# A recommendation tower on one core: a tenth table looked up by TensorE, with the order of work around it changed

## The chip, the cores and the metric

The kernel runs on one core of a Trainium2 chip. The metric is the device time of one execution in microseconds (us), the median of the runs shown. Three runs of the kernel before took 116.45, 115.41 and 117.24 us: a median of 116.45.

## The reference

512 samples, each with 128 dense features and 26 ids, one id for each table. Tables have rows of 128 float32 values; 18 are small (1,000 or 1,250 rows), the others have 12,500 or 125,000. The work, cut to what matters:

```python
e = stack([tbl_f[ids[:, f]] for f in range(26)], axis=1)            # 512 x 26 x 128
combined = concatenate([dense[:, None, :], e], axis=1)              # 512 x 27 x 128
interactions = einsum('bnd,bmd->bnm', combined, combined)
flat = interactions[:, TRIU_I, TRIU_J]                              # 351 pairs of each sample
h = concatenate([dense, flat, dense], axis=1)                       # 512 x 607
h = maximum(h @ W_top1 + b_top1, 0.0)                               # 512 columns
h = maximum(h @ W_top2 + b_top2, 0.0)                               # 256 columns
y = h @ W_top3                                                      # 512 x 1
```

## The kernel before

**Two ways to fetch rows.** Nine tables (`LOOKUP` and `LAST`, all of 1,000 rows) are loaded whole by SP's queue and looked up by TensorE. The other 17 are gathered row by row by GpSimd, one indirect DMA of 128 rows for each table and each tile of 128 samples: 4 tiles x 17 = 68 gathers, in six groups (`gather_groups`) of 4, 4, 4, 3, 1 and 1 tables.

**A lookup.** A table lies in SBUF as 125 partitions x 8 chunks of 128 values. `spread_ids` (L344) copies the table's 512 ids to all partitions by a matmul into PSUM (`want`). VectorE compares them with the row numbers in two halves of 3 chunks each (`hot`, L502), ScalarE makes the last 2 chunks of the one-hot with Abs and Relu (L579, L586). The table itself is cut into a high part, a cast by ScalarE (`part` 0, L584), and a low part, table minus high part by VectorE in one instruction (`part` 1, L506). `lookup` (L349) then multiplies: 8 chunks by the high part, the spread of the ids for the lookup three later, 8 chunks by the low part. ScalarE copies the 512 columns out (L591). One-hots and parts lie in rings of three, tables in a ring of five: SP's `load_table` waits until the table five before has been subtracted (L275). VectorE's `build` for a lookup waits for the spread ids, for ScalarE's `apart`, for the ring, and before the subtraction for the high part.

**Tiles.** For each tile of 128 samples, gathered groups are transposed by TensorE into one of two PSUM banks (`group`, L379) and copied out by VectorE or ScalarE (L260); a bank is free when the use two before has been copied. `gram` makes the 27 x 27 products in four quarters (L395). VectorE's `samples_to_rows` (L529) brings them into rows in nine transposes (`zf`); TensorE's `zt` (L406) transposes those, ScalarE copies (L264), and layer 1 (L427, after a part from the dense features, L419), layer 2 (L443) and layer 3 (L452) follow with ReLUs on both VectorE and ScalarE.

**Order.** `steps` writes out by hand the order of TensorE's work; VectorE and ScalarE walk the same list and do their part of it. In the list before: nine lookups with the groups of tile 0 among them, after the last the dense inputs and the bias columns, then tile by tile `gram` with layer 1 of the tile before between its quarters and, behind the last quarter, layer 2, dense part and layer 3 of it, then `zt`. The gathers of tile t + 2 wait until the same group of tile t has been transposed (L309).

SP issues the loads in this order: `idx`, `ids_i`, table 0, dense inputs, biases, the other tables, the weights. TensorE warms up with five matmuls of the identity before the first spread.

## Time and profile before

| | |
|---|---|
| median of 3 runs | 116.45 us (115.41 to 117.24) |
| profiled execution | 116.66 us, span 113.7 us |
| granted TensorE clock, mean | 0.969 |
| TensorE matmuls busy | 97.3 us (86%), 1,481 |
| VectorE busy | 63.3 us (56%) |
| ScalarE busy | 53.5 us (47%) |
| GpSimd busy | 70.6 us (62%) |
| chain that ended last, by engine | TensorE 58%, GpSimd 20%, issue 9%, VectorE 4%, ScalarE 3%, DMA 2% |

The span is what the profiler saw of the program on the core; the profiled execution's time is 2.96 us longer. All times in the rows are us from the span's start unless marked ns. Matmuls are pipelined and their ends are modelled: a group's busy time reaches a little into the next group's start, so costs are better read from one start to the next. `x8` counts passes; a matmul with float32 operands shows two. The granted clock is 1.00 at 2.4 GHz and 0.50 at 1.2 GHz.

### The profile page before, as it was taken

The page shows a single profiled execution, that of the slowest core. Times are in us where ns is not written, and L with a number is a line of the kernel's source. Part 1 is how long each engine was busy: PE and PEld are TensorE (multiplying, and loading weights), DVE is VectorE, ACT ScalarE, POOL GpSimd, SP SyncE. Part 2 cuts the span into 40 slices and gives each one's busy share as a digit, 9 for nine tenths or more (in the row PEclk, how much of TensorE's full clock was granted, in tenths as well). Part 3 has the DMA queues.
Part 4 walks back from the last instruction along what each step waited for, and adds up shares of the span by engine and source line. Part 5 has one row for each costly group of instructions (what it writes and reads, how often), then busy time and mean ns, then how long its engine had stood idle before and what let it go on. Part 6 is the DMA issues. An engine that isn't in the chain of part 4 may idle for free.

```text
span 113.7 us, 3368 instructions
## 1 busy us (share of the span) xinstructions
PE 97.3 (86%) x1481; PEld 77.6 (68%) x1481; DVE 63.3 (56%) x91; ACT 53.5 (47%) x83; POOL 70.6 (62%) x75
## 2 busy tenths in 40 slices
PE   4949999999959999958995999869997935999792
PEld 4626767768636888846873888738896814997780
DVE  5399999999999999641264221811026230036110
ACT  4199999999996693642116003150221402012121
POOL 2777778788787786877777776777777660000000
PEclk9999999999999999996799999999999999599999
DMA  2999999999996111112211222122222110000000
GB/s 41 249 272 232 235 256 242 239 222 249 262 230 187 50 49 46 46 46 58 63 52 46 72 56 53 46 68 53 52 62 53 52 46 23 6 6 0 0 0 1
DMA packets 5876, 11.44 MB, mean 101 GB/s; under 512 B 1973, under 2 KB 3005, under 8 KB 5862
## 3 DMA queue, kind: packets, MB, share of 16 engines
q1 hardware_dynamic: 3686, 6.77, 24.6%
q0 software_dynamic: 2176, 4.46, 16.0%
q8 instruction: 11, 0.18, 0.6%
q14 instruction: 3, 0.02, 0.1%
HBM read 11.23 MB, written 0.00 MB: 99 GB/s over the span
## 4 chain that ended last, share of the span: by engine, by line
PE 58%; POOL 20%; issue 9%; DVE 4%; ACT 3%; DMA 2%; POOLq 1%; ACTq 0%
PE mm_ps L358 32%; POOL emb L311 20%; PE gram_ps L395 6%; PE tr_ps L379 6%; PE mm_ps L427 5%; DVE zf L529 2%; PE mm_ps L321 2%; DMA emb<-in_tbl,idx 2%; PE gram_ps L348 2%; PE l_ps L443 2%; PE l_ps L348 2%; ACT apart L579 1%; POOLq L125 1%; PE l_ps L452 1%; DVE x_all L511 1%
## 5 line engine op out<-in xcount | busy, mean ns | idle before, releaser
L311 POOL DMA_INDIRECT emb<-in_tbl,idx x68 | 69.8, 1026 | 22.1 <-issue 19.8
L358 PE MATMUL mm_ps<-hot_ring,part_ring 125*128 125x512 f32 x144 | 37.7, 412 | 1.4 <-ACT part_ring L584 1.4
L358 PEld LDWEIGHTS mm_ps<-hot_ring,part_ring 125*128 125x128 f32 x144 | 27.1, 195 | 9.0 <-ACT part_ring L584 2.2
L529 DVE STREAM_TRANSPOSE zf<-gram_ps 128x96 f32<-128x96 f32 x36 | 10.2, 283 | 17.6 <-PE gram_ps L395 16.5
L379 PE MATMUL tr_ps<-ident,emb 128*128 128x128 f32 x68 | 12.4, 296 | 7.6 <-DMA emb<-in_tbl,idx 3.3
L502 DVE TENSOR_TENSOR hot_ring<-gram_ps,row 125x1536 fp32r<-125x1536 f32 x10 | 17.1, 1750 | 1.4 <-PE l_ps L348 1.3
L260 ACT COPY x_all<-tr_ps 128x128 f32<-128x128 f32 (+2 forms) x16 | 8.4, 545 | 15.3 <-PE tr_ps L379 15.2
L379 PEld LDWEIGHTS tr_ps<-ident,emb 128*128 128x128 f32 x68 | 8.1, 146 | 10.6 <-issue 5.7
L395 PE MATMUL gram_ps<-x_all 128*32 128x27 f32 x1024 | 14.3, 201 | 1.2 <-ACT x_all L260 1.0
L395 PEld LDWEIGHTS gram_ps<-x_all 128*32 128x32 f32 x1024 | 12.0, 117 | 4.4 <-issue 1.7
L427 PE MATMUL mm_ps<-zt,w1z 126*128 126x128 f32 x96 | 13.8, 300 | 0.6 <-ACT zt L264 0.6
L591 ACT COPY x_all<-mm_ps 128x512 f32<-128x512 f32 x9 | 10.8, 1202 | 6.3 <-PE mm_ps L358 6.2
L502 DVE TENSOR_TENSOR hot_ring<-l_ps,row 125x1536 fp32r<-125x1536 f32 x8 | 13.6, 1747 | 0.0
L427 PEld LDWEIGHTS mm_ps<-zt,w1z 126*128 126x128 f32 x96 | 12.5, 209 | 1.0 <-ACT zt L264 0.8
L260 DVE COPY x_all<-tr_ps 128x512 f32<-128x512 f32 (+1 forms) x8 | 5.1, 640 | 11.8 <-PE tr_ps L379 11.8
L506 DVE TENSOR_TENSOR part_ring<-table_ring,part_ring 125x1024 fp32r<-125x1024 f32 x9 | 10.9, 1213 | 0.0
L608 ACT ACTIVATE h<-mm_ps,cols 128x128 f32<-128x128 f32 x8 | 2.5, 364 | 17.5 <-PE mm_ps L427 17.5
L586 ACT ACTIVATE hot_ring<-apart 125x1024 fp32r<-125x1024 f32 x9 | 9.7, 1078 | 0.0
L584 ACT CAST part_ring<-table_ring 125x1024 fp32r<-125x1024 f32 x9 | 9.5, 1060 | 0.0
L443 PE MATMUL l_ps<-h,w 128*128 128x128 f32 x64 | 8.1, 280 | 0.0
L536 DVE TENSOR_SCALAR h<-mm_ps,cols 128x128 f32<-128x128 f32 x8 | 2.4, 347 | 10.2 <-PE mm_ps L427 10.2
L443 PEld LDWEIGHTS l_ps<-h,w 128*128 128x128 f32 x64 | 7.5, 192 | 0.1
(39 smaller groups left out, 53.5 us busy)
## 6 DMA issues: line engine op xcount, KB each, us to landing
table_ring<-in_tbl SPq DMA_DIRECT2D x9, 448.0 KB
emb<-in_tbl,idx POOLq DMA_INDIRECT x68, 3.1
...
table_ring<-in_tbl SPq DMA_DIRECT2D x9, 52.0 KB
...
```

Source lines behind the costliest of these rows:

```text
L260: return copy(xt[:, t * P:(t + 1) * P, f:f + n], tr_ps[tr_use("group", t, g) % 2][:, 0:n * P].rearrange("p (f s) -> p s f", f=n))
L311: nc.gpsimd.indirect_dma_start(out=emb[:, t % 2, COL[f], :], out_offset=None, in_=tables[f], in_offset=bass.IndirectOffsetOnAxis(ap=idx[:, ...
L358: last = nc.tensor.matmul(mm_ps[o % 2][:, 0:B], part(o, k)[:, c * D:(c + 1) * D], hot(o, c, c + 1), start=(c == 0 and k == 0), stop=(c == ...
L379: last = nc.tensor.transpose(tr_ps[u % 2][:, i * P:(i + 1) * P], emb[:, t % 2, COL[f], :], ident[:])
L395: last = nc.tensor.matmul(gram_ps[j * QUAD:(j + 1) * QUAD, i * QUAD:i * QUAD + N], x_all[:, s * N:s * N + QUAD], xt[:, s, :], start=True, ...
L427: last = nc.tensor.matmul(layer1_ps(m), w1z[:, k, m * P:(m + 1) * P], zt[:, k, :], start=False, stop=(k == NCH - 1), skip_group_check=True)
L443: last = nc.tensor.matmul(layer2_ps(m), w2[:, k, m * P:(m + 1) * P], h1[:, k, :], start=(k == 0), stop=(k == K1 - 1))
L502: nc.vector.tensor_tensor(hot(o, lo, hi), want(o)[0:RP, :].unsqueeze(1).to_broadcast(shape), row[0:RP, k, lo:hi].unsqueeze(2).to_broadcast ...
L506: nc.vector.tensor_tensor(part(o, 1), table(o), part(o, 0).bitcast(F32), ALU.subtract).then_inc(s_part1, 1)
L529: nc.vector.transpose(zf[:, :, end - QUAD:end], gram[:, c:c + NCH, :]).then_inc(s_zf, 1)
L586: nc.scalar.activation(hot(o, c, c + BY_ACT), apart[:], ACT.Relu, bias=1.0, scale=-1.0).then_inc(s_hot_act, 1)
L591: nc.scalar.copy(xt[:, :, LOADED[o] + 1], mm_ps[o % 2][:, 0:B]).then_inc(s_lcopy, 1)
```

## The change

- Table 11 joins `LOOKUP`, and table 18 (1,250 rows, 10 chunks) becomes `LAST`: ten lookups. 16 tables are left to gather, in five groups of 4, 4, 4, 3 and 1: 64 gathers.
- The subtraction of the low part is cut in two halves, the order on VectorE is comparison, half, comparison, half, and TensorE waits for each half. For lookup 0 both comparisons come first, and VectorE waits only for the first copy of the spread ids (`s_want0`). The last lookup's comparisons cover 4 chunks each.
- `ids_i` is loaded through ScalarE's queue, so SP's table loads move up by one issue.
- Groups of tile 0 are transposed after lookups 4 to 7 and 9 (before: after 2 to 5 and 7); ScalarE copies the first four, VectorE the fifth. The dense inputs are transposed after lookup 8 of 0 to 9.
- `w1_sum` and the bias columns come behind the first group of tile 1. The dense part is cut in halves; in tile 0 they lie between the quarters of `gram`.
- Layer 2 is cut in halves. For tiles 1 and 2 of layers 1 and 2, three of layer 1's four column blocks lie between the groups behind `zt`, the fourth and both halves of layer 2 between the next tile's `gram` quarters. Layer 3 comes behind the next tile's `zt`.

The diff, cut to its core:

```diff
--- before.py
+++ after.py
@@ -20,8 +20,8 @@
 ACT = mybir.ActivationFunctionType
 
 P = 128
-LOOKUP = [0, 16, 17, 19, 20, 21, 25, 5]
-LAST = 11
+LOOKUP = [0, 16, 17, 19, 20, 21, 25, 5, 11]
+LAST = 18
 ROWS_A_CHUNK = 125
 BANK = 512
 QUAD = 32
@@ -55,12 +55,12 @@
 def steps(lookups):
 
     after_lookup = {
-        2: [("group", 0, 0)],
-        3: [("group", 0, 1)],
-        4: [("group", 0, 2)],
-        5: [("group", 0, 3)],
-        7: [("group", 0, 4), ("group", 0, 5)],
-        8: [("inputs", 0, 0), ("inputs", 0, 1)],
+        4: [("group", 0, 0)],
+        5: [("group", 0, 1)],
+        6: [("group", 0, 2)],
+        7: [("group", 0, 3)],
+        8: [("inputs", 0, 0)],
+        9: [("group", 0, 4)],
     }
     order = []
     for o in range(lookups):
@@ -70,21 +70,31 @@
     def gram(t, *between):
         return [step for q in range(4) for step in [("gram", t, q)] + list(between[q])]
 
-    def half(t, h):
-        return [("layer1", t, 2 * h), ("layer1", t, 2 * h + 1)]
+    def layer1(t, *which):
+        return [("layer1", t, m) for m in which]
+
+    def layer2(t, *which):
+        return [("layer2", t, h) for h in which]
+
+    def dense(t, *which):
+        return [("dense", t, h) for h in which]
 
     def groups(t, *which):
         return [("group", t, g) for g in which]
 
-    def behind(t):
-        return [("layer2", t - 1, 0), ("layer2", t - 1, 1), ("dense", t, 0), ("layer3", t - 1, 0)]
-
-    order += groups(1, 0) + gram(0, groups(1, 1), groups(1, 2), groups(1, 3), [("dense", 0, 0)])
-    order += groups(1, 4, 5) + groups(2, 0) + [("zt", 0, 0)] + groups(2, 1)
-    order += gram(1, half(0, 0), half(0, 1), groups(2, 2), behind(1)) + [("zt", 1, 0)] + groups(2, 3, 4, 5)
-    order += gram(2, half(1, 0), half(1, 1), groups(3, 0), behind(2)) + [("zt", 2, 0)] + groups(3, 1, 2)
-    order += half(2, 0) + groups(3, 3, 4, 5) + gram(3, half(2, 1), [], [], behind(3)) + [("zt", 3, 0)]
-    return order + half(3, 0) + half(3, 1) + [("layer2", 3, 0), ("layer2", 3, 1), ("layer3", 3, 0)]
+    order += groups(1, 0) + [("w1_sum", 0, 0), ("inputs", 0, 1)]
+    order += gram(0, groups(1, 1), dense(0, 0), dense(0, 1), groups(1, 2, 3, 4)) + [("zt", 0, 0)]
+    order += gram(1, layer1(0, 0, 1), layer1(0, 2, 3), groups(2, 0), layer2(0, 0, 1) + dense(1, 0, 1))
+
+    def between(t):
+
+        return ([("zt", t, 0), ("layer3", t - 1, 0)] + groups(t + 1, 1, 2) + layer1(t, 0) + groups(t + 1, 3)
+                + layer1(t, 1) + groups(t + 1, 4) + layer1(t, 2))
+
+    order += between(1)
+    order += gram(2, layer1(1, 3), layer2(1, 0), layer2(1, 1), dense(2, 0, 1) + groups(3, 0)) + between(2)
+    order += gram(3, layer1(2, 3), layer2(2, 0), layer2(2, 1), dense(3, 0, 1) + [("zt", 3, 0), ("layer3", 2, 0)])
+    return order + layer1(3, 0, 1, 2, 3) + layer2(3, 0, 1) + [("layer3", 3, 0)]
 
 
 def build(nc, dense, ids, lookup_ids, tables, W1, W1_pairs, b1, W2, b2, W3, out):
@@ -116,10 +126,10 @@
     STEPS = steps(NL)
 
     uses = [step for step in STEPS if step[0] in ("inputs", "group", "zt")]
-    BY_V = [("inputs", 0, 0)] + [("group", t, g) for t, g in ((0, 0), (0, 2), (1, 1), (1, 3), (2, 1), (2, 3), (3, 1), (3, 3))]
+    BY_V = [("inputs", 0, 0)] + [("group", t, g) for t, g in ((0, 4), (1, 1), (2, 1), (2, 3), (3, 1), (3, 3))]
     COPIED_BY = ["V" if use in BY_V else "A" for use in uses]
     NC = K1 + K2 + K2
...
@@ -242,6 +253,10 @@
             by_dve = RCH[o] - BY_ACT
             return [0, by_dve // 2, by_dve]
 
+        def half_cut(o):
+
+            return [0, RCH[o] // 2 * D, RCH[o] * D]
+
         def want(o):
 
             return [gram_ps[:, 0:BANK], gram_ps[:, BANK:2 * BANK], l2_ps[0][:], l2_ps[1][:]][o % 4]
@@ -272,12 +287,11 @@
 
             def load_table(o):
                 if o >= TABLES:
-                    sp.wait_ge(s_part1, o - TABLES + 1)
+                    sp.wait_ge(s_part1, 2 * (o - TABLES + 1))
                 rows = tables[LOADED[o]].rearrange("(p c) d -> p (c d)", c=RCH[o])
                 sp.dma_start(table(o)[0:full, :], rows[0:full]).then_inc(s_table[o], 16)
                 sp.dma_start(table(o)[full:RP, :], rows[full:RP]).then_inc(s_table[o], 16)
 
-            sp.dma_start(ids_i[:], lookup_ids).then_inc(s_ids, 16)
             load_table(0)
             sp.dma_start(dense_sb[:], dense.rearrange("(t p) d -> p t d", p=P)).then_inc(s_dense, 16)
             sp.dma_start(small[0:K1, :], b1.rearrange("(k p) -> k p", p=P)).then_inc(s_small, 16)
@@ -350,11 +364,14 @@
             def lookup(o):
                 if o >= 2:
                     pe.wait_ge(s_lcopy, o - 1)
-                for k, made in enumerate((s_part0, s_part1)):
-                    pe.wait_ge(made, o + 1)
+                for k in range(2):
                     for c in range(RCH[o]):
                         if k == 0:
+                            if c == 0:
+                                pe.wait_ge(s_part0, o + 1)
                             one_hot_made(o, c)
+                        elif c * D in half_cut(o):
+                            pe.wait_ge(s_part1, 2 * o + 1 + half_cut(o).index(c * D))
                         last = nc.tensor.matmul(mm_ps[o % 2][:, 0:B], part(o, k)[:, c * D:(c + 1) * D],
                                                 hot(o, c, c + 1), start=(c == 0 and k == 0),
                                                 stop=(c == RCH[o] - 1 and k == 1))
@@ -407,15 +424,16 @@
                                                ident[:])
                 last.then_inc(s_tr, 1)
 
-            def layer1_dense(t):
-                if t == 0:
+            def layer1_dense(t, h):
+                if t == 0 and h == 0:
                     pe.wait_ge(s_w1sum, 1)
                     tr_copied(tr_use("inputs", 0, 0))
                     pe.wait_ge(s_lcopy, NL)
-                else:
+                elif t > 0 and h == 0:
                     pe.wait_ge(s_h1v, 2 * t)
+                elif t > 0:
                     pe.wait_ge(s_h1a, 2 * t)
-                for m in range(K1):
+                for m in range(h * K1 // 2, (h + 1) * K1 // 2):
                     nc.tensor.matmul(layer1_ps(m), w1a[:, m * P:(m + 1) * P], dense_t[:, t * P:(t + 1) * P],
                                      start=(m % (K1 // 2) == 0), stop=False, skip_group_check=True)
 
@@ -429,19 +447,19 @@
                 if m % (K1 // 2) == 1:
                     last.then_inc(s_l1, 1)
 
-            def layer2(t):
-                if t == 0:
+            def layer2(t, h):
+                if h == 0 and t == 0:
                     pe.wait_ge(s_w2, 16)
-                else:
+                elif h == 0:
                     pe.wait_ge(s_y, t)
                     pe.wait_ge(s_h2a, t)
-                early, late = range(K1 // 2), range(K1 // 2, K1)
-                order = [(k, m) for k in early for m in range(K2)] + [(k, m) for m in range(K2) for k in late]
+                first = range(K1 // 2)
+                order = [(k, m) for k in first for m in range(K2)] if h == 0 else [(k + K1 // 2, m) for m in range(K2) for k in first]
                 for k, m in order:
                     if m == 0:
-                        pe.wait_ge(s_h1v if k in early else s_h1a, 2 * t + k % (K1 // 2) + 1)
+                        pe.wait_ge(s_h1v if h == 0 else s_h1a, 2 * t + k % (K1 // 2) + 1)
                     last = nc.tensor.matmul(layer2_ps(m), w2[:, k, m * P:(m + 1) * P], h1[:, k, :],
-                                            start=(k == 0), stop=(k == K1 - 1))
+                                            start=(k == 0), stop=(k == K1 - 1), skip_group_check=True)
                     if k == K1 - 1:
                         last.then_inc(s_l2, 1)
 
...
@@ -454,7 +472,7 @@
                 last.then_inc(s_l3, 1)
 
             warm()
-            spread_ids(0, want(0))
+            spread_ids(0, want(0)).then_inc(s_want0, 1)
             spread_ids(0, want(3)).then_inc(s_want, 1)
             for o in (1, 2):
                 spread_ids(o, want(o)).then_inc(s_want, 1)
@@ -490,20 +508,37 @@
                 nc.vector.tensor_copy(ids_r[:], ids_i[:]).then_inc(s_ids_r, 1)
                 dve.wait_ge(s_row, 1)
 
+            def compare(o, i):
+                k, lo, hi = KINDS.index(RCH[o]), hot_cut(o)[i], hot_cut(o)[i + 1]
+                shape = [RP, hi - lo, B]
+                nc.vector.tensor_tensor(hot(o, lo, hi), want(o)[0:RP, :].unsqueeze(1).to_broadcast(shape),
+                                        row[0:RP, k, lo:hi].unsqueeze(2).to_broadcast(shape),
+                                        ALU.is_equal).then_inc(s_hot, 1)
+
+            def second_part(o, i):
+                lo, hi = half_cut(o)[i], half_cut(o)[i + 1]
+                if i == 0:
+                    dve.wait_ge(s_part0, o + 1)
+                nc.vector.tensor_tensor(part(o, 1)[:, lo:hi], table(o)[:, lo:hi], part(o, 0)[:, lo:hi].bitcast(F32),
+                                        ALU.subtract).then_inc(s_part1, 1)
+
             def build(o):
+
+                if o == 0:
+                    dve.wait_ge(s_want0, 1)
+                    compare(o, 0)
+                    compare(o, 1)
+                    second_part(o, 0)
+                    second_part(o, 1)
+                    return
                 dve.wait_ge(s_want, o + 1)
-                if o > 0:
-                    dve.wait_ge(s_apart, BY_ACT * (o + 1))
+                dve.wait_ge(s_apart, BY_ACT * (o + 1))
                 if o >= RING:
                     dve.wait_ge(s_look, o - RING + 1)
-                k, cuts = KINDS.index(RCH[o]), hot_cut(o)
-                for lo, hi in zip(cuts, cuts[1:]):
-                    shape = [RP, hi - lo, B]
-                    nc.vector.tensor_tensor(hot(o, lo, hi), want(o)[0:RP, :].unsqueeze(1).to_broadcast(shape),
-                                            row[0:RP, k, lo:hi].unsqueeze(2).to_broadcast(shape),
-                                            ALU.is_equal).then_inc(s_hot, 1)
-                dve.wait_ge(s_part0, o + 1)
-                nc.vector.tensor_tensor(part(o, 1), table(o), part(o, 0).bitcast(F32), ALU.subtract).then_inc(s_part1, 1)
+                compare(o, 0)
+                second_part(o, 0)
+                compare(o, 1)
+                second_part(o, 1)
 
             def inputs_copy():
                 u = tr_use("inputs", 0, 0)
@@ -555,7 +590,7 @@
                     build(i + RING)
                 elif what == "inputs" and i == 0:
                     inputs_copy()
-                elif what == "lookup" and i == NL - 1:
+                elif what == "w1_sum":
                     w1_sum()
                 elif what == "group" and tr_copied_by("V", what, t, i):
                     group_copy(t, i)
...
@@ -620,6 +655,7 @@
                 act.wait_ge(s_l3, t + 1)
                 nc.scalar.copy(y[0:1, t * P:(t + 1) * P], layer3_ps()).then_inc(s_y, 1)
 
+            act.dma_start(ids_i[:], lookup_ids).then_inc(s_ids, 16)
             for o in range(RING):
                 build(o)
             for what, t, i in STEPS:
```

## Rows read from the trace of the kernel before

**Rows 1.** Chain that ended last: start us, us, what (the last gather's landing)

```profile
92.28 2.47 DMA emb<-in_tbl,idx
```

**Rows 2.** Timeline of TensorE, lookup stage: start us, busy us, engine, line, operation, operands

```profile
3.99 0.79 PE L348 MATMUL gram_ps<-ids_r,pick 9*128 9x512 f32 x1
...
7.49 3.73 PE L358 MATMUL mm_ps<-hot_ring,part_ring 125*128 125x512 f32 x8 [1.44 <-ACT part_ring L584]
...
11.56 3.92 PE L358 MATMUL mm_ps<-hot_ring,part_ring 125*128 125x512 f32 x16
15.42 0.50 PE L348 MATMUL gram_ps<-ids_r,pick 9*128 9x512 f32 x1
15.85 3.92 PE L358 MATMUL mm_ps<-hot_ring,part_ring 125*128 125x512 f32 x16
...
22.08 0.60 PE L379 MATMUL tr_ps<-ident,emb 128*128 128x128 f32 x4
22.43 2.08 PE L358 MATMUL mm_ps<-hot_ring,part_ring 125*128 125x512 f32 x8
```

**Rows 3.** Timeline of VectorE, the first lookups

```profile
5.24 3.42 DVE L502 TENSOR_TENSOR hot_ring<-gram_ps,row 125x1536 fp32r<-125x1536 f32 x2 [1.29 <-PE l_ps L348]
...
9.86 3.42 DVE L502 TENSOR_TENSOR hot_ring<-gram_ps,row 125x1536 fp32r<-125x1536 f32 x2
13.20 1.21 DVE L506 TENSOR_TENSOR part_ring<-table_ring,part_ring 125x1024 fp32r<-125x1024 f32 x1
14.33 3.41 DVE L502 TENSOR_TENSOR hot_ring<-l_ps,row 125x1536 fp32r<-125x1536 f32 x2
```

**Rows 4.** Timeline of GpSimd, two gathers

```profile
13.41 1.82 POOL L311 DMA_INDIRECT emb<-in_tbl,idx  x1 [0.30 <-issue]
15.54 0.94 POOL L311 DMA_INDIRECT emb<-in_tbl,idx  x1 [0.30 <-issue]
```

**Rows 5.** Timeline of TensorE, tiles 0 and 1

```profile
51.75 0.89 PE L379 MATMUL tr_ps<-ident,emb 128*128 128x128 f32 x4 [1.72 <-DVE dense_t L512]
...
58.26 1.13 PE L419 MATMUL mm_ps<-dense_t,w1a 128*128 128x128 f32 x8
...
61.31 0.52 PE L406 MATMUL tr_ps<-ident,zf 128*126 128x128 f32 x3 [0.42 <-DVE zf L529]
...
62.99 1.00 PE L395 MATMUL gram_ps<-x_all 128*32 128x27 f32 x64
63.91 1.60 PE L427 MATMUL mm_ps<-zt,w1z 126*128 126x128 f32 x12
...
70.30 2.05 PE L443 MATMUL l_ps<-h,w 128*128 128x128 f32 x16
72.18 1.06 PE L419 MATMUL mm_ps<-dense_t,w1a 128*128 128x128 f32 x8
...
74.30 0.55 PE L406 MATMUL tr_ps<-ident,zf 128*126 128x128 f32 x3
```

**Rows 6.** TensorE by stretches: from:to, length, busy us (count), granted clock, DMA share, GB/s

```profile
52.00:55.30 3.30, 3.30 (x122) 0.50 0.20 50
59.20:62.40 3.20, 1.58 (x11) 1.00 0.17 44
74.30:88.03 13.73, 12.13 (x321) 1.00 0.22 55
91.20:96.30 5.10, 1.88 (x69) 1.00 0.15 39
```

**Rows 7.** Costliest groups of the page: busy us, mean ns, then idle before

```profile
L591 ACT COPY x_all<-mm_ps 128x512 f32<-128x512 f32 x9 | 10.8, 1202 | 6.3 <-PE mm_ps L358 6.2
```

**Rows 8.** Timeline of TensorE, tile 3 and the tail

```profile
96.31 2.93 PE L427 MATMUL mm_ps<-zt,w1z 126*128 126x128 f32 x12
99.16 2.04 PE L395 MATMUL gram_ps<-x_all 128*32 128x27 f32 x192
...
104.89 0.55 PE L406 MATMUL tr_ps<-ident,zf 128*126 128x128 f32 x3
```

11 lines of the change are left out of this document (6 added, 5 removed).

## The prediction

> **What bounds the kernel now.** I read the chain of work that ended last first. It runs back from the last copy through tile 3's arithmetic to the landing of the last gather at 94.75 us (92.28 + 2.47) [rows 1], and from there back through GpSimd's gathers, one behind the other. So the end is set by 68 gathers plus an 18 us tail on TensorE. I read TensorE next, because a gather that goes away helps only if TensorE isn't just behind. In the lookup stage its rows follow one another without idle time [rows 2]; then its busy time by stretches: from 74.30 to 88.03 it is busy 12.13 of 13.73 us [rows 6]: it has no slack before the gathers' end, and idles for long only from 91.2 to 96.3. The reader is to see two bounds that lie close together: the change shortens the one and lengthens the other.
>
> **GpSimd: four gathers fewer, and shorter stalls.** One table less is four gathers less (64 for 68). One costs 0.94 busy and 0.30 issue, 1.25 us: 5.0 us. Some take longer: the one that began at 13.41 took 1.82, ending 0.82 us behind the end of the VectorE subtraction that ran from 13.20 to 14.41 [rows 3, 4]. A gather that starts inside a subtraction seems to wait for its end. Nine of 68 gathers were stretched, by 5.5 us in all. Halved subtractions last about 0.68 us each, so a gather that starts in one waits at most 0.56, on average over all starting points 0.13 per half: 10 x 2 x 0.13 = 2.6 us for 5.5. The last landing moves from 94.75 to 94.75 - 5.0 - 2.9 = 86.9 us; bounds are 89.7 (stretches as now) and 84.3 (none). TensorE will want the last group only at about 93 us (below), so none of this is on the path any more: GpSimd hands the bound over to TensorE, and what counts from here is TensorE's own line.
>
> **Lookup stage on TensorE.** A 1,250-row table is 10 chunks, twice (high and low part): 20 matmuls. Sixteen take 3.86 us (11.56 to 15.42), 0.241 each; a spread of ids 0.43 (15.42 to 15.85); four transposes 0.35 (22.08 to 22.43) [rows 2]. The start at 7.49 doesn't move: it waits for ScalarE's cast, which stands behind two Abs of the second copy of the ids. Then: the first 8 matmuls run to 11.13 (a spread's 0.43 before 11.56); 156 matmuls 37.6; 7 spreads 3.0; 15 transposed tables 1.3; the dense transposes 0.5: 53.5 us, by TensorE alone.
>
> **VectorE in the same stage.** It was never idle from 5.24 on, at 4.47 us a lookup (9.86 to 14.33: two comparisons 3.34, the subtraction 1.13) [rows 3]. The new s_want0 lets it start when the first spread is done: 3.99 + 0.79, so 4.82 for 5.24. Ids through ScalarE's queue are about 0.5 us earlier, but TensorE's warm-up matmuls last until the first spread at 3.99 anyway, so I price that at nothing (hidden behind the warm-up; if that were gone, 0.5 us at most); SP's table loads start 0.5 us earlier, also hidden, since SP waits for VectorE from the sixth table on. A half subtraction has no row. Bounds: 0.565 (half of 1.13, no fixed cost) and 1.13 (no cheaper than a whole). From the two sizes, (1.75 - 1.21) / 512 = 1.05 ns an element, a half is 0.68 long and follows 0.60 after its start; I take 0.60, because the line through both sizes leaves a fixed part of 0.14. A lookup is then 3.34 + 1.20 = 4.54, and the 1,250-row one, with 2,048-column comparisons (2.20) and 640-column halves (0.73), 5.9. VectorE no longer copies groups in this stage: ScalarE does, four of them, each of a bit more than half a lookup copy's time, and it now stands idle for 6.3 us ahead of its lookup copies [rows 7]. Nine at 4.54 from 4.82 is 45.7; the last table's second comparison ends at 45.7 + 2.2 + 0.75 + 2.2 = 50.9. Behind it TensorE still has 6 chunks of the high part and 10 of the low: 16 x 0.241 = 3.9, so 54.8. That is later than 53.5: VectorE decides, and TensorE stands for some 1.2 us in the last lookup. Lookups end at 54.8 (before: 49.3), +5.5.
>
> The Trainium skill, "VectorE: DVE Perf Modes", section on the TRN2 errata, speaks against the halving: an operation from SBUF pays a fixed cost per instruction, about 150 cycles of a 0.96 GHz clock by its count, and it advises against small tiles. By its formula a half is 0.69 us and not 0.68, so its sum would end less than 0.2 us later. The trace agrees in kind, with its fixed part of 0.14 [rows 3].
>
> **From the last lookup to tile 0's zt.** Before, the dense inputs were transposed after all lookups, and the next group waited 1.72 us for VectorE's two copies; the clock then fell to half (0.50 granted from 52.0 to 55.3) [rows 5, 6]. Now the inputs lie under the last lookup, and the dense halves stand between the quarters of gram 0. What is waited for is ScalarE's last lookup copy, 1.2 us [rows 7], so gram 0 starts at 56.1. Four quarters at 0.85 (between the 0.66 and the 0.92 that rows of them show [rows 5, 8]), one group 0.46, eight dense passes 0.96: gram 0 ends at 60.9. Then VectorE writes zf: from the end of gram 0 at 58.26 to zt at 61.31 it was 3.05 [rows 5], so zt 0 is at 63.95. Before it was at 61.31: +2.6. Only 12 transposes, about 1.2 us, lie in that gap.
>
> **Tile 1.** Its quarters, layer 1 of tile 0 and one group are the same work in the same order as before: 62.99 to 70.30, 7.31 us [rows 5]. The zt costs 0.42, then 7.31: 71.7. Layer 2 and dense (1.88 from 70.30 to 72.18, and 0.96) fill most of the 3.2 us until zf is there, a little more than behind gram 0 as VectorE started later: zt 1 at 74.9. Before, layer 3 stood in front of zt and waited for VectorE's ReLU; now zt goes first and layer 3 covers its copy. Before, zt 1 was at 74.30 [rows 5]: 0.6 later now.
>
> **Tile 2.** From zt 1 to zt 2 there were 12.13 us of work [rows 6], with 9 tables transposed; now 16, so +7 x 0.09 = 12.8 by this row. Adding pieces instead: the 7.31 of above with one group in it, layer 2 and dense 2.84, 12 more tables 1.2, zt and layer 3 about 0.9: 12.3. I take 12.4. But only dense and one group (1.4 us) now lie between gram 2's end and zf, which takes 3.25: 1.85 of waiting. zt 2 at 74.9 + 14.25 = 89.15. The last gathers landed 2 us before.
>
> **Tile 3 and tail.** Same work less the group of a next tile (0.44), less 0.7 since gram quarters ran at 0.66 without gathers (192 passes, three quarters, in 1.98 us up to the next row at 101.14 [rows 8]); between the end of gram and zt 2.3 of waiting: 13.55, zt 3 at 102.7. From zt on nothing changes: 104.89 [rows 8] to the span's end was 8.81. 111.5 us.
>
> The profiled execution took 116.66 for a span of 113.7, 2.96 outside; 111.5 + 2.96 = 114.5. Its time stands 0.2 above the median of 116.45, so I set the sums beside the median as they are.
>
> **The clock.** That is without any fall of TensorE's clock. Before, it was at 0.50 (1.2 of 2.4 GHz) twice, for 3.3 us each: once behind 1.72 us of idleness, once behind the wait for the last gathers (1.88 busy of 5.1) [rows 5, 6]. From 96.31 on 12 passes of layer 1 took 2.93 [rows 8]; the same 12 take 1.60 at full clock [rows 5]: a fall costs 1.3 to 1.5, I take 1.4. It did not fall from 59.2 to 62.4, with 1.58 busy of 3.2 [rows 6]. The change removes both places, and makes three gaps of its own: before zt 0 (some 2.1 us in two pieces), zt 2 (1.85), zt 3 (2.3), each as long as the first that tripped it, and none sure to. One fall is my likeliest: 114.5 + 1.4 = 115.9 us.
>
> **Rivals.**
> - No fall, and all gaps are only gaps: 114.5, and 113.6 if the pieces of tile 2 and 3 cost their lower sums. For it: the stretch at 59.2. Against it: three gaps of about 2 us. 0.25.
> - The new gaps trip the clock two or three times: the zt of tiles 0, 2 and 3 wait for VectorE's nine transposes, TensorE restarts at half speed, and layer 1 behind it doubles. 117.3 with two, 118.7 with three: slower than before, from the second fall on. For it: the 1.72 us gap. 0.27.
> - The halved subtraction costs more than the line says (contended reads, waits between halves): at 0.70 for 0.60, 20 halves are 2.0 us, and the last lookup ends at 56.8: 117.9 with one fall. For it: VectorE has no idle time in this stage. Against it: both sizes lie where a constant fixed part puts them. 0.07.
> - The change doesn't unbind the gathers: GpSimd goes on stretched or waits for a transposed group before it can reuse emb, and the last lands after 93. It would have to be 6 us later than my sum; at 95 the end is about as before, 116.5. 0.03.
> - One fall, my forecast: 0.38.
>
> **Numbers.** The range takes in the no-fall case with its lower pieces, 113.6, and nearly three falls, 118.6. About 2% (2.3 us) is what a measurement of this kernel tells from no change. Faster by more than that is below 114.1: about two thirds of the no-fall case and a little of one fall, 0.22. Slower is above 118.8: three falls, or a dear halving with two, 0.14. The rest 0.64. The likeliest case alone spans 114.9 to 116.9.
>
> **What would show it.** VectorE from 4.8 without idleness to about 51.6, halves of 0.68; last gather landed before 88 with no wait of a transpose for it; TensorE waiting for a comparison near 50, lookups done at 54.8; gram 0 at 56.1; idle time of TensorE put down to zf before the zt of tiles 0, 2 and 3; zt 3 at 102.7 plus 1.4 per fall, and the granted clock in those places. A gather on the last chain, lookups ending before 54 or after 56, or a clock that falls nowhere or thrice would make me wrong.

## The result, and the profile after

The changed kernel takes 119.84 us (median of four runs, 119.26 to 121.25); the kernel before took 116.38 beside it. The ratio is 1.031, interval 1.020 to 1.042: **slower**. The forecast was 115.9 us in a range of 113.6 to 118.6. Some executions of a kernel fall into a slower state; the ratios leave them out, and where a median below has a second figure in brackets, it is the median without them (here 119.47).

From the page of the kernel after: the shares of each engine, the granted clock in 40 slices, TensorE's instruction queue (packets, MB, share) and the chain that ended last.

```profile
span 117.7 us, 3412 instructions
...
PE 102.0 (87%) x1498; PEld 82.4 (70%) x1498; DVE 68.1 (58%) x102; ACT 57.9 (49%) x86; POOL 63.9 (54%) x72
...
PEclk9999999999999999999999855999999999999999
...
q8 instruction: 12, 0.20, 0.7%
...
PE 80%; DVE 9%; issue 5%; ACT 3%; POOL 1%; POOLq 0%
```

The chain no longer passes through the gathers: GpSimd had 20% of it before and has 1% now. The bound did move to TensorE, but TensorE's own line is 4.0 us longer than the old chain was (span 117.7 for 113.7). Its busy time grew by 4.7 us, about what the added lookup's 20 passes are, and the gathers' gain is gone.

What TensorE waited for, from its waits (us in total, times, longest):

```profile
PE tr_ps L423 <- DVE zf L564: 5.0, 4, 1.9
PE gram_ps L412 <- issue: 3.5, 3, 1.6
```

The first line was expected: zt behind zf. The second was not. "issue" is time in which the engine waited for nothing that the profile shows, and before, no quarter of `gram` had any.

GpSimd and VectorE did what was forecast. The last gather, and VectorE's first lookups and last table, which answer to [rows 1], [rows 4] and [rows 3]:

```profile
84.48 0.94 POOL L325 DMA_INDIRECT emb<-in_tbl,idx  x1 [0.30 <-issue]
```

```profile
4.75 3.42 DVE L514 TENSOR_TENSOR hot_ring<-gram_ps,row 125x1536 fp32r<-125x1536 f32 x2 [1.84 <-PE gram_ps L362]
...
11.48 0.68 DVE L522 TENSOR_TENSOR part_ring<-table_ring,part_ring 125x512 fp32r<-125x512 f32 x1
12.08 1.75 DVE L514 TENSOR_TENSOR hot_ring<-gram_ps,row 125x1536 fp32r<-125x1536 f32 x1
...
49.14 2.28 DVE L514 TENSOR_TENSOR hot_ring<-gram_ps,row 125x2048 fp32r<-125x2048 f32 x1
```

The last gather starts at 84.48 for 92.28. A half subtraction takes 0.68, and the next operation starts 0.60 after it.

TensorE is where the time went. Its timeline answers to [rows 2], [rows 5] and [rows 8]:

```profile
11.87 5.62 PE L375 MATMUL mm_ps<-hot_ring,part_ring 125*128 125x512 f32 x16
...
56.87 0.74 PE L412 MATMUL gram_ps<-x_all 128*32 128x27 f32 x64 [0.56 <-ACT x_all L626]
57.54 0.66 PE L396 MATMUL tr_ps<-ident,emb 128*128 128x128 f32 x4
58.13 0.95 PE L412 MATMUL gram_ps<-x_all 128*32 128x27 f32 x63
60.73 0.21 PE L412 MATMUL gram_ps<-x_all 128*32 128x27 f32 x1 [1.65 <-issue]
60.96 0.68 PE L437 MATMUL mm_ps<-dense_t,w1a 128*128 128x128 f32 x4
61.57 0.94 PE L412 MATMUL gram_ps<-x_all 128*32 128x27 f32 x64
62.44 0.71 PE L437 MATMUL mm_ps<-dense_t,w1a 128*128 128x128 f32 x4
63.09 0.67 PE L412 MATMUL gram_ps<-x_all 128*32 128x27 f32 x54
64.93 0.31 PE L412 MATMUL gram_ps<-x_all 128*32 128x27 f32 x10 [1.18 <-issue]
65.17 0.98 PE L396 MATMUL tr_ps<-ident,emb 128*128 128x128 f32 x7
...
68.25 0.87 PE L423 MATMUL tr_ps<-ident,zf 128*126 128x128 f32 x3 [1.15 <-DVE zf L564]
...
70.07 2.93 PE L445 MATMUL mm_ps<-zt,w1z 126*128 126x128 f32 x12
72.93 0.94 PE L412 MATMUL gram_ps<-x_all 128*32 128x27 f32 x64
73.80 1.60 PE L445 MATMUL mm_ps<-zt,w1z 126*128 126x128 f32 x12
...
88.14 1.05 PE L461 MATMUL l_ps<-h,w 128*128 128x128 f32 x8 [0.55 <-issue]
...
92.15 0.33 PE L412 MATMUL gram_ps<-x_all 128*32 128x27 f32 x16 [0.63 <-issue]
...
95.52 0.52 PE L423 MATMUL tr_ps<-ident,zf 128*126 128x128 f32 x3 [1.52 <-DVE zf L564]
...
108.85 0.52 PE L423 MATMUL tr_ps<-ident,zf 128*126 128x128 f32 x3 [1.93 <-DVE zf L564]
```

Read it from one start to the next. Tile 0's `gram` runs from 56.87 to 65.17, 8.3 us where 4.8 were forecast. In it TensorE stands still twice, for 1.65 and 1.18 us, both times inside a quarter: one pass ahead of its end, and ten. Nothing that the program makes can come one pass before the end of a quarter; all operands of its 64 passes lie in `x_all`. Between the two resumptions lie 1 + 4 + 64 + 4 + 54 = 127 passes. These two stops were what had to be explained.

Behind it the clock falls: layer 1 of tile 0 takes 2.93 us from 70.07, where the next twelve passes take 1.60. The same stretch from the table by stretches (from:to, length, busy us (count), granted clock, DMA share, GB/s), at 1.2 of 2.4 GHz:

```profile
66.70:73.50 6.80, 5.65 (x122) 0.50 0.20 51
```

The half clock thus lasted from 66.7 to 73.5, about twice as long as each of the two falls before (3.3 us).

### The profile page after: what moved, and what is told of

Same layout as the page of the kernel before. It is cut to its first block, busy times and chain, and to the rows that moved or that the text cites. A ratio compares the mean times of both kernels' runs of the same rounds, so it can differ in the third digit from the quotient of the medians.

```text
span 117.7 us, 3412 instructions
## 1 busy us (share of the span) xinstructions
PE 102.0 (87%) x1498; PEld 82.4 (70%) x1498; DVE 68.1 (58%) x102; ACT 57.9 (49%) x86; POOL 63.9 (54%) x72
## 4 chain that ended last, share of the span: by engine, by line
PE 80%; DVE 9%; issue 5%; ACT 3%; POOL 1%; POOLq 0%
PE mm_ps L375 36%; PE gram_ps L412 11%; PE mm_ps L445 11%; DVE zf L564 9%; PE l_ps L461 5%; PE tr_ps L396 5%; PE mm_ps L335 2%; PE gram_ps L362 2%; PE tr_ps L423 2%; PE l_ps L470 2%; PE l_ps L362 2%; PE mm_ps L437 1%; ACT apart L614 1%; ACT x_all L626 1%; ACT part_ring L619 1%
## 5 line engine op out<-in xcount | busy, mean ns | idle before, releaser
L325 POOL DMA_INDIRECT emb<-in_tbl,idx x64 | 63.1, 986 | 20.9 <-issue 18.9
L375 PE MATMUL mm_ps<-hot_ring,part_ring 125*128 125x512 f32 x164 | 44.3, 423 | 1.4 <-ACT part_ring L619 1.4
L375 PEld LDWEIGHTS mm_ps<-hot_ring,part_ring 125*128 125x128 f32 x164 | 32.1, 202 | 10.6 <-ACT part_ring L619 2.2
L514 DVE TENSOR_TENSOR hot_ring<-gram_ps,row 125x1536 fp32r<-125x1536 f32 (+1 forms) x12 | 22.0, 1838 | 2.3 <-PE gram_ps L362 1.8
L275 ACT COPY x_all<-tr_ps 128x512 f32<-128x512 f32 (+2 forms) x14 | 8.4, 611 | 16.1 <-PE tr_ps L396 16.0
L522 DVE TENSOR_TENSOR part_ring<-table_ring,part_ring 125x512 fp32r<-125x512 f32 (+1 forms) x20 | 13.9, 700 | 0.0
L619 ACT CAST part_ring<-table_ring 125x1024 fp32r<-125x1024 f32 (+1 forms) x10 | 10.7, 1075 | 0.2 <-DMA table_ring<-in_tbl 0.2
L396 PE MATMUL tr_ps<-ident,emb 128*128 128x128 f32 x64 | 10.0, 279 | 0.5 <-issue 0.5
L275 DVE COPY x_all<-tr_ps 128x512 f32<-128x512 f32 (+2 forms) x6 | 3.6, 602 | 8.4 <-PE tr_ps L396 8.4
L571 DVE TENSOR_SCALAR h<-l_ps,cols 128x128 f32<-128x128 f32 x4 | 1.4, 342 | 12.2 <-PE l_ps L461 12.2
```

Source lines behind the costliest of these rows:

```text
L275: return copy(xt[:, t * P:(t + 1) * P, f:f + n], tr_ps[tr_use("group", t, g) % 2][:, 0:n * P].rearrange("p (f s) -> p s f", f=n))
L325: nc.gpsimd.indirect_dma_start(out=emb[:, t % 2, COL[f], :], out_offset=None, in_=tables[f], in_offset=bass.IndirectOffsetOnAxis(ap=idx[:, ...
L375: last = nc.tensor.matmul(mm_ps[o % 2][:, 0:B], part(o, k)[:, c * D:(c + 1) * D], hot(o, c, c + 1), start=(c == 0 and k == 0), stop=(c == ...
L396: last = nc.tensor.transpose(tr_ps[u % 2][:, i * P:(i + 1) * P], emb[:, t % 2, COL[f], :], ident[:])
L514: nc.vector.tensor_tensor(hot(o, lo, hi), want(o)[0:RP, :].unsqueeze(1).to_broadcast(shape), row[0:RP, k, lo:hi].unsqueeze(2).to_broadcast ...
L522: nc.vector.tensor_tensor(part(o, 1)[:, lo:hi], table(o)[:, lo:hi], part(o, 0)[:, lo:hi].bitcast(F32), ALU.subtract).then_inc(s_part1, 1)
```

## The experiments

Thirteen kernels. Each ratio is to the kernel before, measured beside it; a kernel without a ratio had too few runs for an interval (stream3, shift64 and shift128 a single one). "Block gaps" sums TensorE's idle "issue" time at the points explained below, in the profiled execution; the kernel before has 0.6 and the changed kernel 4.0. Other idle "issue" time, such as the 0.5 us in front of a transpose at 66.67 in the changed kernel, lies elsewhere in the count and is not in it.

| kernel | what it is | median us | ratio | span | block gaps |
|---|---|---|---|---|---|
| order9 | everything but the tenth table | 113.84 | 0.983 (0.974 to 0.993) | 111.3 | 3.9 |
| table10_old | only the tenth table | 118.18 | 1.017 (1.008 to 1.027) | 117.3 | 4.3 |
| half_old | before, halved subtraction | 113.41 | 0.973 (0.969 to 0.978) | 111.4 | 2.2 |
| gram0_old | after, old order in `gram` 0 | 119.9 (118.8) | | 117.5 | 3.1 |
| fill_gaps | after, layer 2 behind the last quarter | 118.33 (117.24) | | 115.8 | 4.2 |
| stream3 | after, 512 more passes in tile 3 | 131.65 | | 129.8 | 9.5 |
| shift64 | after, 32 more passes in front | 120.13 | | 118.2 | 1.9 |
| shift128 | after, 64 more passes in front | 132.0 | | 130.2 | 3.1 |
| after64 | after, 64 instructions at lookup 3 | 121.38 (121.07) | 1.040 (1.033 to 1.047) | 119.2 | 1.2 |
| order9_64 | order9 with the same | 118.34 (116.37) | | 114.6 | 1.7 |
| after_s64 | after, 64 instructions spread out | 116.76 (116.47) | 1.003 (0.998 to 1.007) | 115.3 | 3.0 |
| fill10_s64 | the last with fill_gaps | 114.84 | 0.990 (0.986 to 0.994) | 113.0 | 1.8 |
| order9_fill | order9 with fill_gaps' order | 112.57 | 0.964 (0.958 to 0.970) | 109.7 | 1.1 |

### The parts of the change alone

order9 keeps the order, the halves and the ids' queue, and drops the table:

```diff
-LOOKUP = [0, 16, 17, 19, 20, 21, 25, 5, 11]
-LAST = 18
+LOOKUP = [0, 16, 17, 19, 20, 21, 25, 5]
+LAST = 11
```

> The changed kernel without the tenth table: nine lookups and 68 gathers as before, but the new order, the halved subtraction and the ids through ScalarE's queue. Supply theory (TensorE's sequencer runs out of instructions inside gram, which the new order of tile 0 causes): the gaps before which no engine is waited for stay in gram 0, about 2.8 us, gram 0 starts near 51.5 and ends near 60; the last gather lands near 92 (5.0 later than with 64 gathers), so the end is bound by it again and comes at 115 to 117 us, near the kernel before. Table theory (the 4.8 us of additional lookup are what costs): the gaps are small and the time is 115 or less.

table10_old has the table in the old order with whole subtractions:

```diff
-    order += gram(0, groups(1, 1), dense(0, 0), dense(0, 1), groups(1, 2, 3, 4)) + [("zt", 0, 0)]
+    order += groups(1, 0) + gram(0, groups(1, 1), groups(1, 2), groups(1, 3), [("dense", 0, 0)])
...
-                for k in range(2):
+                for k, made in enumerate((s_part0, s_part1)):
```

> The kernel before with only the tenth table: ten lookups, 64 gathers, the old order and the whole subtraction. Supply theory: gram 0 keeps three groups between its quarters and has no gap over 0.7 us, so it costs 5.7 us; all stages are 5 us later than before, of which the idle time ahead of the last gathers (3.3 us) and the fall of the clock behind it come back: 116.5 to 117.5 us, 2.5 us less than the changed kernel. Table theory: 119 to 120 us, as the changed kernel, whatever the order.

half_old is the kernel before (nine tables, its order) with halved subtractions, `s_want0` and the ids through ScalarE's queue:

> The kernel before with its nine tables and its order, and only the halved subtraction, the earlier start of VectorE (s_want0) and the ids through ScalarE's queue. If the gain of 2.5 us of the nine-table kernel with the new order comes from the gathers (stretched by 2.0 us in place of 5.6, the last one issued at 88.8 in place of 92.3), this has it too: 113 to 114 us. If it comes from the order of TensorE's work, this stays near 116 us.

The table alone costs 1.7%, the rest alone gains 1.7% (both intervals exclude no change, but neither is clear of 2%); together they should cancel, and they cost 3.1%. So about 3% or 3.5 us is an interaction of the two, give or take 1.7%. Between order9 and after, which differ in the table and what it brings along, lie 6.0 us.

The interaction isn't made of the block gaps: order9 has as many of them (3.9 us) as after (4.0). What both parts take away is one and the same wait. Before, TensorE stood 3.3 us for the last gathers; in order9, table10_old and after it doesn't wait for a gather at all, so together the two parts gain this once. The clock goes the same way: it fell twice before, once in table10_old, never in order9 (1.00 granted throughout), and once, for twice as long, in after. That these two account for the whole interaction is likely, but no run isolates it.

half_old tells where the gain of the rest comes from: it is as fast as order9 within their intervals, in the old order. Its gathers are stretched less, 994 ns in the mean for 1,026: 3.4 us in all for 5.6, where its expectation had 2.0. The last one starts at 90.23 for 92.28 [rows 1], which is 2.05 of the 3.3 us that half_old gains. Its profile also has no fall of the clock, where the kernel before had two, and VectorE's earlier start and the ids' queue are in it too, so the rest of the gain isn't told apart. TensorE still waits for the last two gathers, but shortly:

```profile
91.77 0.33 PE L386 MATMUL tr_ps<-ident,emb 128*128 128x128 f32 x1 [0.87 <-DMA emb<-in_tbl,idx]
92.78 0.33 PE L386 MATMUL tr_ps<-ident,emb 128*128 128x128 f32 x1 [0.69 <-DMA emb<-in_tbl,idx]
```

The expectation that order9 would be bound by its 68 gathers missed: none stands in front of TensorE there. And table10_old came out slower than expected, with a stop of its own in `gram` 0, again inside a quarter, nine passes ahead of its end:

```profile
63.28 0.76 PE L395 MATMUL gram_ps<-x_all 128*32 128x27 f32 x55
65.43 0.28 PE L395 MATMUL gram_ps<-x_all 128*32 128x27 f32 x9 [1.40 <-issue]
```

### Is it the order inside `gram` 0?

```diff
-    order += gram(0, groups(1, 1), dense(0, 0), dense(0, 1), groups(1, 2, 3, 4)) + [("zt", 0, 0)]
+    order += gram(0, groups(1, 1), groups(1, 2), groups(1, 3), dense(0, 0, 1) + groups(1, 4)) + [("zt", 0, 0)]
```

> The changed kernel with one edit of the list: between the quarters of gram 0 the groups 1, 2 and 3 of tile 1 as before, the dense halves behind the last quarter. Supply theory: 256 instructions take at least about 4 us to supply, and the instructions of gram 0 with what lies between are about as many as now, so gaps stay, but the 12 transposes and the dense part that now stand behind or between are consumed in them: gram 0 ends 0.5 to 1.5 us earlier or the gap before zt shrinks, 118.5 to 119.5 us. If it is the dense part between the quarters that stalls (a wait on its operands that the profile doesn't name), the 1.65 us gap goes and the time is 117 to 118.

```profile
58.09 0.74 PE L412 MATMUL gram_ps<-x_all 128*32 128x27 f32 x63
60.49 0.21 PE L412 MATMUL gram_ps<-x_all 128*32 128x27 f32 x1 [1.67 <-issue]
...
62.38 0.67 PE L412 MATMUL gram_ps<-x_all 128*32 128x27 f32 x55
64.15 0.28 PE L412 MATMUL gram_ps<-x_all 128*32 128x27 f32 x9 [1.10 <-issue]
```

No. Other work stands between the quarters, and the stops stay at the same pass counts, 127 apart, with nearly the same lengths. Where they lie doesn't depend on what TensorE does there, but on how many instructions it has done. Its time, 119.9 (118.8), is nearer to what this theory expected (118.5 to 119.5) than to the 117 to 118 of a stall by the dense part.

### The count that decides: 256 instructions

Each matmul pass is two instructions of TensorE (weight load and matmul), and some waits are instructions of their own. I counted them in the compiled programs, up to the pass at which each stop ends:

```
kernel        TensorE's instruction at which a stop inside a stream of passes ends
before        966
after         710  966  1989  2245
gram0_old     710  966  1989
table10_old   966  1221  1478  2246  2757
order9        710  1222  1477  1989  2245  2757
order9_fill   710  1222
shift64       966  1990  2245  3014
stream3       710  966  1989  3014  3270  3526  3782
remainder by 256: 197 or 198 for all of them
```

So TensorE gets its instructions in blocks of 256, and where it runs through a block faster than the next one arrives, it stands. The profile's page has the supply as a DMA queue of its own: q8, 12 packets and 0.20 MB after, 11 and 0.18 before. One packet is thus 16 KB, 256 instructions of 64 bytes; stream3, with 512 passes or 1,024 instructions more, has 16. Why the remainder is 197 and not 0 I don't know.

The Trainium skill, "Runtime: NRT & Kernel Launch", section "Instruction fetch mechanics", gives the same size: refills in 16 KiB blocks of 256 instructions, over a DMA queue that the sequencer drives. The trace agrees in size. The same section of the Trainium skill calls the cost of a crossing "mostly hidden"; here it was up to 1.65 us in the changed kernel and 2.45 in stream3, so that holds for slow passes only, and the measurement decides.

The packets of q8 can be followed one by one in the traces, and they tie the stops to the supply directly. In after, one packet ran from 57.92 to 59.16 and the next from 62.61 to 63.54; TensorE went on at 60.73 and 64.93, 1.57 and 1.39 us behind their ends. At every stop of over 0.5 us at a block end, in all these kernels, the passes resume 1.2 to 1.6 us behind the end of a packet.

stream3 measures how long a block takes, with nine quarters in a row in tile 3, behind all gathers (the 512 added passes write the same sums again and stand for no work of the reference):

```diff
-                for i in range(q * GPACKS, (q + 1) * GPACKS):
+                packs = list(range(q * GPACKS, (q + 1) * GPACKS))
+                if t == 3 and q == GB - 1:
+                    packs += list(range(PACKS)) * 2
+                for i in packs:
```

> The changed kernel with the last quarter of gram 3 followed by all four quarters of it twice more, the same values written again: nine quarters without anything between, 576 passes, each with its weight load, and no gathers running. Supply theory: behind the first 256 instructions or so TensorE stands at every further 256 (128 passes), each such block taking 2.8 to 4.2 us, so the nine quarters take 13 to 18 us. Without a supply bound they take 9 x 0.69 = 6.2 us, as the three quarters in a row of the kernel before (1.98 us).

```profile
102.38 1.04 PE L415 MATMUL gram_ps<-x_all 128*32 128x27 f32 x99
104.44 1.28 PE L415 MATMUL gram_ps<-x_all 128*32 128x27 f32 x128 [1.01 <-issue]
107.89 1.27 PE L415 MATMUL gram_ps<-x_all 128*32 128x27 f32 x128 [2.18 <-issue]
111.62 1.93 PE L415 MATMUL gram_ps<-x_all 128*32 128x27 f32 x128 [2.45 <-issue]
115.07 1.49 PE L415 MATMUL gram_ps<-x_all 128*32 128x27 f32 x93 [1.53 <-issue]
```

The profile shows the block directly: 128 passes, then a stop, every 3.45 to 3.73 us. TensorE itself needs 1.28 for them. The nine quarters took 14.1 us (102.4 to 116.5), inside the 13 to 18 expected. The packets tell what makes up a block's time: each left 1.03 to 1.14 us behind the resumption before it, took 0.9 to 1.1, and passes went on 1.4 to 1.6 us behind its end. So only one block is fetched ahead, while TensorE runs the one before it. The queue's row from 105.5 to 106.6 shows that one packet:

```profile
q8 instruction: 1, 0.02, 5.4%
```

The time doesn't depend on TensorE's own pace. The third block ran at a granted clock of 0.50, its passes took 1.93 in place of 1.28, and the next resumption came 3.45 us later all the same:

```profile
109.40:116.50 7.10, 3.35 (x222) 0.50 0.02 5
```

With gathers beside it a block took longer: 60.73 to 64.93 is 4.2, and the added time lies ahead of the packet, which left 1.88 us behind the resumption. The stream of short `gram` passes alone went no faster than this; lookup passes, at 0.24 us each, take some 31 us for a block and never meet it. The stops come right behind the lookups, where passes of 0.24 us turn into passes of 0.01.

shift64 moves the count: 16 small matmuls (32 passes, 64 instructions) behind the spreads of the ids, whose result nobody reads.

```diff
+            for _ in range(16):
+                nc.tensor.matmul(mm_ps[1][:, 0:8], ident[:], ident[:, 0:8], start=True, stop=True)
```

> The changed kernel with 16 matmuls of 8 columns (32 passes, 64 instructions) added behind the first spreads, in TensorE's idle time before the first lookup; their result is not used. Supply theory: the gaps in gram stand at fixed counts of TensorE's instructions, so each comes 32 passes earlier in the program: the first after about 31 passes of gram 0's second quarter in place of 63, the second after about 22 of its fourth in place of 54. Otherwise they stay where they are. If the additional activity warms the clock sooner, the lookups end up to 1.7 us earlier; else within 0.3.

```profile
66.85 0.39 PE L412 MATMUL gram_ps<-x_all 128*32 128x27 f32 x22
67.47 0.57 PE L412 MATMUL gram_ps<-x_all 128*32 128x27 f32 x42 [0.24 <-issue]
```

The stop moved by 32 passes, from pass 54 of the last quarter to pass 22, and the two stops in `gram` 0 shrank from 2.83 us to 0.24. The first, expected behind pass 31 of the second quarter, didn't come: its packet was in by 55.92, under the lookups. The added passes were far dearer than expected: 0.21 us each, and the lookups ended 5.8 us later. Yet the profiled span is only 0.5 longer (118.2): more than 5 us came back behind the lookups, block gaps and clock together. shift128 doubles the shift:

> The same with 32 such matmuls (64 passes, 128 instructions). Supply theory: the gaps come 64 passes earlier in the program: the first near the end of gram 0's first quarter or in the group behind it, the second near the end of the third quarter or its dense half. Otherwise they stay.

Its stop came 58 passes into the third quarter, as forecast (instruction 966 again), 0.98 long. Its 64 added passes push the first lookup to 19.60, so its time tells no more.

### Moving the block ends without passes

after64 puts 64 instructions that only wait for a semaphore that is long there in front of lookup 3; order9_64 does so on order9, where there was less to gain.

```diff
+                if o == 3:
+                    for _ in range(128):
+                        pe.wait_ge(s_ident, 1)
```

> The changed kernel with 64 instructions added to TensorE's stream in front of lookup 3 (waits on a semaphore long reached, two to an instruction), nothing else. Supply theory: the crossings of 256-instruction blocks come 32 passes earlier, one of them under the last lookup where there is time to supply, so the 2.8 us of gaps in gram 0 shrink to under 0.5, as in the run with 32 added passes; with the shorter gaps the clock also falls less often. Gram 0 takes 5.5 us in place of 8.4 and the time is 2 to 4 us less: 116 to 117.5. If the gaps belong to the place in the program or to the gathers' transfers, the time stays at 119.5 to 120.

> The same 64 instructions in the nine-table kernel with the new order, whose gaps at the block ends sum to 3.9 us in small pieces (0.26 to 0.82 each). Supply theory: the gaps move but most do not vanish, since each third quarter of gram or so is still supplied too late; 0 to 2 us less, 112 to 114 us. Otherwise unchanged, 113.8.

```profile
27.66 3.65 PE L378 MATMUL mm_ps<-hot_ring,part_ring 125*128 125x512 f32 x8 [2.36 <-issue]
```

Both missed. In a row the waits stop TensorE for 2.36 us, and eight lookup passes behind them take 3.65 for some 1.9: the clock fell (0.50 granted from 27.7 to 31.0), and in after64 twice more later on. The remedy was dearer than the illness, though `gram` 0 now took 5.5 us. after_s64 spreads the same 64 over the matmuls of lookups 3 to 6, behind passes of 0.24 us:

```diff
                         if k == 0:
...
+                        if o in (3, 4, 5, 6):
+                            for _ in range(2):
+                                pe.wait_ge(s_ident, 1)
```

> The changed kernel with the same 64 added instructions, but one in front of each matmul of lookups 3 to 6, where TensorE's sequencer has 0.24 us for two instructions. If the stop of 2.4 us in the run before was only the 64 instructions standing together, the lookups end within 0.5 us of 55.3. Supply theory: gram 0 then takes 5.5 to 6.1 us in place of 8.4 (one gap of at most 0.5 left), and the time falls by 2 to 3.5 us to 116.3 to 117.8. If what the table costs in the new order has nothing to do with the blocks, 119.5 to 120.

```profile
61.24 0.38 PE L415 MATMUL gram_ps<-x_all 128*32 128x27 f32 x22
62.10 0.57 PE L415 MATMUL gram_ps<-x_all 128*32 128x27 f32 x42 [0.48 <-issue]
...
65.80 0.52 PE L426 MATMUL tr_ps<-ident,zf 128*126 128x128 f32 x3 [1.39 <-DVE zf L567]
```

Expected and hit: 116.76 for 119.84, 3.1 us less (3.0 by the figures in brackets; the ratios' intervals don't meet), with 64 instructions more and not one pass less. `gram` 0 starts at 57.25, and the groups behind it at 62.61: 5.4 us for 8.3. zt 0 is at 65.80 for 68.25, and the clock doesn't fall there (1.00 granted from 65 to 70). It falls once at the tail instead, where layer 1's last 24 passes take 3.80 us for 2.94. By stages, the profiled execution is 2.45 us shorter up to zt 0, where the block gaps went from 2.83 to 0.48. From zt 0 to zt 1 it is 2.4 shorter without the fall of the clock. It then loses 1.1 in tiles 2 and 3 (the block gaps of tile 2 grew from 1.18 to 1.74) and 1.4 in the tail, where the fall now lies, half as long as in after. That leaves 2.4 of span: most of it is `gram` 0, some the shorter fall. This is the run that settles the mechanism: it leaves the work, the order and the data alone, and beside the 64 instructions themselves it changes only where block ends lie.

### The waits for zf, and the best version

fill_gaps puts layer 2 of tiles 1 and 2 back behind the last quarter, where TensorE otherwise waits for zf:

```diff
-    order += gram(2, layer1(1, 3), layer2(1, 0), layer2(1, 1), dense(2, 0, 1) + groups(3, 0)) + between(2)
+    order += gram(2, layer1(1, 2), layer1(1, 3), groups(3, 0), layer2(1, 0, 1) + dense(2, 0, 1)) + between(2)
```

> The changed kernel with layer 2 of tiles 1 and 2 put back behind the last quarter of the next gram, under VectorE's transposes, and two blocks of layer 1 between the quarters. Gap theory (the waits of 1.5 and 1.9 us before zt 2 and zt 3 are TensorE's time lost): both shrink to below 0.5 us, the time falls by 2.4 to 3 us to about 117. Supply theory adds: fewer long instructions between the quarters of gram 2 and 3, so gaps without a releaser may grow there by up to 1 us each, and the gain is 1 to 2 us.

The waits for zf went from 5.0 to 1.3 us, the span from 117.7 to 115.8. Half of the 3.7 us was given back, 0.95 of it at one place: with short `gram` passes now close together, the stop at instruction 2245 grew from 0.63 to 1.58.

fill10_s64 joins both remedies on ten tables; order9_fill is fill_gaps' order on nine.

> The ten-table kernel with layer 2 back behind the last quarters, and the 64 instructions spread in the same way: both remedies together. Supply theory: gaps of gram 0 under 0.5 us, waits for zf before zt 2 and 3 under 0.3 us, the gaps in gram 2 moved: 114.5 to 116 us. That is about as the kernel before and 2 to 3 us more than nine tables with the same order (112.6), since TensorE is the bound and the tenth table is 4.8 us of its own work. If ten tables could win, it would be under 112.6.

> The nine-table kernel with the new order, and layer 2 of tiles 1 and 2 behind the last quarter of the next gram, under VectorE's transposes, as it was before. The waits for zf before zt 2 and zt 3 (0.8 and 1.9 us) shrink below 0.3, and the gaps at the block ends in gram 2 and 3 grow, by about 1 us in the ten-table kernel: net gain 1 to 1.5 us, 112.3 to 113 us. If the gaps take all of it back, 113.8.

order9_fill is the best of all, 3.6% faster than before. Its two block gaps in the whole run are 0.55 each, the waits for zf 1.7 in all, and there is one wait for the last gather, so both engines are nearly level:

```profile
56.16 0.82 PE L412 MATMUL gram_ps<-x_all 128*32 128x27 f32 x50 [0.55 <-issue]
...
92.36 0.33 PE L396 MATMUL tr_ps<-ident,emb 128*128 128x128 f32 x1 [1.44 <-DMA emb<-in_tbl,idx]
```

With the same order and the gaps of `gram` 0 mended, the tenth table still costs 2.3 us (114.84 for 112.57; 3.0 by the two ratios). That is its price: 20 passes at 0.24 are 4.8 us on TensorE, and it saves 1.8 to 2.5 elsewhere, of which that one gather wait is 1.4. Mending the block ends of after took 3.1 of the 6.0 us between order9 and after; but order9's own gaps weren't mended, so this says what the gaps cost, not that the table made them.

## Why the prediction was wrong

By its steps, in order.

1. **The gathers hand the bound over: right.** The last gather starts at 84.48, and with the 2.47 that a landing took [rows 1] it is there at 87.0 (forecast 86.9). None is on the chain. All gathers' stretches together fell from 5.6 to 2.7 us (forecast 2.6). half_old, with nine tables, has 3.4, and is 2.7% faster than before with this and the three other small edits.
2. **VectorE and the halves: right.** Start 4.75 (4.82), halves 0.68 with the next start after 0.60, 4.53 a lookup (4.54), last comparison ended at 51.4 (50.9), the difference being a wait of 0.43 for ScalarE in the second lookup. The Trainium skill, "VectorE: DVE Perf Modes", section on the TRN2 errata, would have a half at 0.69; the rows say 0.68, so that the trace agrees. The dear halving is out.
3. **Lookups end at 54.8: near.** 55.25, but for another reason. The second lookup's 16 passes took 5.62 us from 11.87, for 3.92 before [rows 2], a slower start that the sum didn't have; it used up the 1.2 us for which TensorE was to wait for VectorE. stream3 has the same lookups, and its second took 4.07: there the forecast's wait stands (1.06 us), and the lookups ended at 55.23 all the same.

```profile
51.47 3.93 PE L375 MATMUL mm_ps<-hot_ring,part_ring 125*128 125x512 f32 x16 [1.06 <-DVE hot_ring L517]
```

4. **From the last lookup to tile 0's zt: wrong, and the step that failed.** I gave four quarters 0.85 each and `gram` 0 4.8 us. It took 8.3: 2.83 in two stops at block ends, 0.7 because rows ran longer. With 0.3 for the later start of `gram` 0 and 0.45 for the lookups, zt 0 is at 68.25 for 63.95, +4.3. In every kernel without added passes or instructions the block that ends at instruction 710 begins at pass 213, and the next one at pass 340 or 341. Before, pass 213 was in the first quarter of `gram` 0, at some 52.9, and the next block began at about 56.4: the passes between lay in the stretch at half clock, 52.0 to 55.3 [rows 6], and lasted 3.5 us, about what a block takes, so that nothing was seen:

```profile
52.57 1.08 PE L395 MATMUL gram_ps<-x_all 128*32 128x27 f32 x64
...
56.23 0.83 PE L395 MATMUL gram_ps<-x_all 128*32 128x27 f32 x64
...
60.12 0.77 PE L379 MATMUL tr_ps<-ident,emb 128*128 128x128 f32 x5 [0.63 <-issue]
```

The packet for the next block ended at 54.87, 1.56 us ahead of its first pass, the same distance as at the stop of the changed kernel (1.57): the block was there just in time. table10_old, with the same wait for the dense inputs and the same slow passes, has no stop at 710 either. The change removed that wait and the fall; the passes then took 2.2 us of work, and TensorE stood for the rest. So the term "four quarters at 0.85" was mis-sized. The price of the quarters was read from rows that hid a second limit. A hint was there: the stop of 0.63 us before a resumption at 60.12, in front of a transpose, the block end at 966, which I took for nothing.
5. **One fall of the clock: right in number and place, too cheap.** It fell ahead of zt 0 and was back by 73.80; layer 1's first twelve passes took 2.93 us for 1.60, 1.33 more (forecast 1.4). But it lasted twice as long as those before, and the zt and `gram` passes beside layer 1 paid too: from zt 0 to the second half of layer 1 it is 5.55 us, and 3.36 in after_s64 at full clock, so the fall cost 2.2. With it, tile 1 is 1.6 longer than its sum. That there was only one fall is partly luck: the same stage fell in some of these kernels and not in others.
6. **Tiles 2, 3 and the tail: near.** zt 1 to zt 2 took 14.68 for 14.25, with 1.52 of waiting for 1.85 and two block gaps of 0.55 and 0.63 that weren't in it; zt 2 to zt 3 13.33 for 13.55, the wait 1.93 for 2.3; the tail 8.85 for 8.8.
7. **Outside the span: 2.96 taken, 1.77 measured.** It differs from run to run and hid 1.2 us of the miss.

The sum: 111.5 + 4.3 + 1.6 + 0.4 - 0.2 + 0.05 = 117.7, the span; with 1.77 it is the profiled run's 119.47. After the fall that was forecast, 4.8 us of span are left unforecast: 2.83 + 1.18 are block gaps, 0.8 is the higher price of the fall, and smaller misses cancel. No rival had the gaps: I had only engines, queues and the clock as things that could be late, not the instructions themselves. The rival "two or three falls" would have given the time for a reason that didn't happen. And the slower side should have had more than 0.14: the sum took all TensorE work of tiles 0 to 3 as unbroken where the change made its streams denser.

Whether the clock fall at zt 0 comes from the stops stays open. With both stops (after, gram0_old, fill_gaps, stream3) it fell, and with one of 0.48 (after_s64) it didn't; but it also fell with one of 0.22 (fill10_s64) and one of 0.47 (after64). Only its length goes with them: 6.8 us in after and gram0_old, whose two stops are 2.8 together, and half of that in the others.
